# Moving the attention's division and half of its copies between engines, and the first image's token copies and roots to ScalarE

**Trace summary.** One profiled execution on the slowest core, in us unless ns is written; L12 is line 12 of the kernel. 1 busy time (PEld: TensorE's weight loads), 2 busy tenths in 40 slices (PEclk: granted clock), 3 DMA queues, 4 the chain that ended last, 5 costly groups with the idle time before them and its releaser, 6 DMA issues.

```text
span 1011.9 us, 28548 instructions; the slowest of 8 cores (1008.1 to 1011.9 us)
## 1 busy us (share of the span) xinstructions
PE 914.3 (90%) x10800; PEld 612.8 (61%) x10800; DVE 680.1 (67%) x2238; ACT 634.9 (63%) x2055; POOL 235.7 (23%) x169
## 2 busy tenths in 40 slices
PE   2787889999989999999999999999999999999887
PEld 1566646676665655676666655676666656666554
DVE  5574577755778687665787677756778666666662
ACT  3130368656567769666576769765577766777773
POOL 4393000267510000266610000265620000000000
PEclk8697899999999999999999999999999999999997
DMA  7112031211212222211213132201113131212310
GB/s 175 32 36 75 9 67 39 53 46 36 53 53 61 59 68 66 53 37 46 52 35 73 43 89 66 54 15 39 46 29 57 29 76 47 60 53 54 65 28 28
DMA packets 58863, 53.16 MB, mean 53 GB/s; under 512 B 10196, under 2 KB 55960, under 8 KB 58728
## 3 DMA queue, kind: packets, MB, share of 16 engines
q1 hardware_dynamic: 57380, 50.64, 21.0%
q10 hardware_dynamic: 1348, 0.71, 0.4%
HBM read 31.11 MB, written 20.28 MB: 51 GB/s over the span
## 4 chain that ended last, share of the span: by engine, by line
PE 69%; ACT 13%; DVE 8%; issue 6%; POOL 3%; DMA 1%; ACTq 0%; DVEq 0%; POOLq 0%
PE bank L1210 13%; PE bank L1037 9%; PE bank L1199 9%; PE bank L1051 8%; PE bank L1094 8%; PE bank L1176 7%; PE bank L1045 6%; ACT prob L591 4%; ACT probT L600 4%; PE bank L1152 3%; POOL nrm L543 3%; ACT sq L626 3%; DVE prob L996 1%; DVE msc L758 1%; PE bank L1121 1%
## 5 line engine op out<-in xcount | busy, mean ns | idle before, releaser
L600 ACT ACTIVATE probT<-bank 112x512 f32<-112x512 f32 (+1 forms) x296 | 173.6, 587 | 177.6 <-PE bank L1210 177.6
L591 ACT ACTIVATE prob<-msc,nmx 128x196 f32<-128x196 f32 x588 | 264.4, 452 | 24.3 <-DVE nmx L758 15.4
L758 DVE CUSTOM_DVE_ANT_0 msc<-bank,bmask 128x196 f32<-128x196 f32 x588 | 177.0, 356 | 92.9 <-PE bank L1199 91.2
L1210 PE MATMUL bank<-id_s,prob 128*112 128x128 f32 x1176 | 186.4, 281 | 26.3 <-ACT probT L600 23.6
L543 POOL TENSOR_TENSOR nrm<-nrm,nhalf 112x16 f32<-112x16 f32 x56 | 164.8, 2960 | 51.2 <-DVE nrm L935 51.2
L1210 PEld LDWEIGHTS bank<-id_s,prob 128*112 128x112 f32 x1176 | 125.3, 134 | 83.8 <-issue 62.2
L996 DVE TENSOR_TENSOR prob<-prob,rden 128x784 f32<-128x784 f32 x148 | 144.3, 975 | 5.1
L1037 PE MATMUL bank<-xband,qk_s 96*128 96x448 f32 x336 | 140.5, 542 | 0.0
L1199 PE MATMUL bank<-kpad,qwin 32*64 32x196 f32 x2352 | 132.8, 336 | 0.8 <-DVE kpad L824 0.8
L1094 PE MATMUL bank<-wq,xtok 97*112 97x288 f32 x448 | 125.5, 419 | 6.3 <-DVE xT L878 3.7
L1176 PE MATMUL bank<-probT,vring 112*32 112x64 f32 (+1 forms) x4704 | 108.5, 225 | 20.0 <-ACT probT L600 19.6
(11 more groups left out here) (132 smaller groups left out, 991.5 us busy)
## 6 DMA issues: line engine op xcount, KB each, us to landing
vring<-value_map SPq DMA_DIRECT2D x256, 73.5 KB
value_map<-vst SPq DMA_DIRECT2D x56, 168.0 KB
out<-xbuf SPq DMA_DIRECT2D x56, 168.0 KB, 2.1
xbuf<-in_x SPq DMA_DIRECT2D x12, 672.0 KB, 6.1
xbuf<-in_x SPq DMA_DIRECT2D x4, 336.0 KB, 7.7
mask_scratch<-in_table SPq DMA_DIRECT2D x48, 1.5 KB
wq<-in_w1t ACTq DMA_DIRECT2D x2, 192.0 KB
mask_scratch<-bmask SPq DMA_DIRECT2D x1, 294.0 KB
```

The lines of the kernel that those rows point to most:

```text
L591: last = nc.scalar.activation(prob[:, n % PROBS, j, 0:NK], msc[:, n % SCORED, j, :], ACT.Exp, bias=nmx[:, n % SCORED, j:j + 1], scale=-1.0 ...
L600: nc.scalar.activation(probT[:, d % 2, 0:m], psT[0:KA, 0:m], ACT.Copy).then_inc(s_trs.sem, 1)
L758: last = nc.vector.tensor_tensor_reduce(out=msc[:, n % SCORED, j, :], in0=psS[j][:, NK * (n % 2):NK * (n % 2) + NK], in1=bmask[:, pair, :] ...
L1210: last = mm_t(psT[0:KA, 256 * j + 128 * k:256 * j + 128 * k + 128], prob[:, (STEPS * img + d) % PROBS, j, KA * k:KA * k + KA], id_s[:, :])
```

**Timings so far.**

| | us |
|---|---|
| time, median of 3 (lowest to highest) | 1012.72 (1012.67 to 1013.16) |
| the profiled execution's own time | 1013.74 |
| its span, slowest core (of 1008.1 to 1011.9) | 1011.9 |
| TensorE busy (matmul) | 914.3 (90%) |
| VectorE busy | 680.1 (67%) |
| ScalarE busy | 634.9 (63%) |
| GpSimd busy | 235.7 (23%) |

**Computes.**

```python
# x: (32, 192, 56, 56) float32
# layer 0: x = x + L0(gn(x)); 8 heads of 32 channels, each image folded 2 x 2 into 28 x 28 pixels
cn = centers / clip(norm(centers))              # 4 centres of each head and fold (means of 14 x 14)
xn = xf / clip(norm(xf))                        # every token divided by its length
sim = sigmoid(beta + alpha * einsum('bmc,bnc->bmn', cn, xn))
mask = one_hot(argmax(sim, axis=1));  sim = sim * mask
agg = (einsum('bmn,bnc->bmc', sim, vf) + center_values) / (mask.sum(-1) + 1)
out = conv1x1(einsum('bmn,bmc->bnc', sim, agg), W2, b2)
# layer 1: x = x + L1(gn(x)); 6 heads of 32 channels, a 7 x 7 window around every pixel
q, k, v = qkv(gn(x));  q = q * scale            # k and v padded with zeros
attn = softmax(q . k[window] + bias_table, over the 49 places of the window)
out = proj(sum(attn * v[window]))
```

**Change tried.** Three things change. First, the division of the probabilities goes to GpSimd in the steps 24 to 36 and 0 to 10 of every image but the last, and in all steps of the last; VectorE keeps it in steps 11 to 23. The inverted row sums get a second buffer for it. Second, the copy of each step's second turned duo goes from ScalarE to VectorE, except in steps 11 to 31 of images that have a clustering beside them; GpSimd's program becomes a loop over the steps. Third, in the first image ScalarE copies the tokens (the "tok" jobs) and takes the square roots of the lengths of tokens 0 to 3 and 6 of 7, which VectorE then inverts; GpSimd keeps those of 4 and 5. Beside that, most stages of the argmax on VectorE move from after a step's jobs to between its first job and the others.

```diff
--- before.py
+++ after.py
@@ -177,6 +177,9 @@
     by = BY[job[0]]
     if job[0] == "qk" and job[3] == 0 and job[1] == B - 1 and job[2] > 1:
         return "dve"
+
+    if job[0] == "tok" and job[1] == 0:
+        return "act"
     return by if isinstance(by, str) else by[job[3]]
 
 
@@ -185,6 +188,23 @@
 ORDERED = [job for g in sorted(JOBS) for job in JOBS[g]]
 INDEX = {job: n for n, job in enumerate(ORDERED)}
 EMPTIED = {job: sum(emptier(j) == emptier(job) for j in ORDERED[:n + 1]) for n, job in enumerate(ORDERED)}
+
+
+def divider(g):
+
+
+
+
+    return "dve" if g < SS * (B - 1) and CHUNKS <= g % SS < MINIMA[1] else "pool"
+
+
+
+ROOTED = ((0, 4), (6, TT))
+
+
+def copier(g):
+
+    return "act" if g < SS * (B - 1) and CHUNKS <= g % SS < MEAN1 else "dve"
 
 
 def for_scalar(g):
@@ -221,7 +241,7 @@
         prob = sb("prob", [128, PROBS, 2, 2 * KA])
         probT = sb("probT", [KA, 2, 512])
         den = sb("den", [128, 2, 4])
-        rden = sb("rden", [128, 4])
+        rden = sb("rden", [128, 2, 4])
 
         ochan = sb("ochan", [128, 2, BAND])
         bmask = sb("bmask", [128, PAIRS, NK])
@@ -342,6 +362,12 @@
         s_av = Signal("attention_ready", 2 * NBAND)
         s_on = Signal("attention_copied", 3 * NBAND)
 
+        def probabilities(k):
+
+            p = 2 * k % PROBS
+            return prob[:, p:p + 2, :, 0:NK].rearrange("p a b n -> p (a b) n")
+
+        s_length = Signal("lengths_of_the_last_tokens_rooted")
 
         s_job = Signal("side_jobs_filled")
         s_emp = {e: Signal(f"side_jobs_emptied_by_{e}") for e in ("act", "dve")}
@@ -542,8 +568,7 @@
                     q = nrm[:, 32 * c + 16 * h:32 * c + 16 * h + 16]
                     nc.gpsimd.tensor_tensor(q, q, nhalf[0:TOK, 0:1].broadcast_to([TOK, 16]), ALU.pow).then_inc(s_root.sem, 1)
 
-            for img in range(B):
-                inverse_std(img, 0)
+            def centres_and_chunks(img):
 
                 if img == 1:
                     pool.wait_ge(s_rows.sem, 5)
@@ -553,13 +578,34 @@
                 nc.gpsimd.tensor_tensor(rcn[:, :], cn2[:, :], nhalf[0:16, 0:HEADS0], ALU.pow).then_inc(s_crt.sem, 1)
                 if img:
                     chunk(img, 1)
+
+            def rest_of_chunks(img):
+                if img == 0:
+                    for c in range(ROOTED[0][1], ROOTED[1][0]):
+                        inverse_norms(img, c)
+                    return
                 for c in range(2, TT):
-                    if img:
-                        chunk(img, c)
+                    chunk(img, c)
                     inverse_norms(img, c - 2)
                 inverse_norms(img, TT - 2)
                 inverse_norms(img, TT - 1)
-                inverse_std(img, 1)
+
+            for g in range(-SS, END):
+                lay = cluster(g)
+                if lay and lay[1] == MEAN1:
+                    inverse_std(lay[0], 1)
+                if duos(g - 1) and divider(g) == "pool":
+                    k = g - 1
+                    pool.wait_ge(s_rden.sem, k + 1)
+                    four = probabilities(k)
+                    nc.gpsimd.tensor_tensor(four, four, rden[:, k % 2, :, None].broadcast_to([128, 4, NK]), ALU.mult)\
+                        .then_inc(s_norm.sem, 1)
+                if lay and lay[1] == MEAN0:
+                    inverse_std(lay[0], 0)
+                if lay and lay[1] == CENTRE:
+                    centres_and_chunks(lay[0])
+                if lay and lay[1] == CHUNKS:
+                    rest_of_chunks(lay[0])
 
         @block.scalar
         def _(act):
@@ -652,6 +698,10 @@
                     elif gb == 0 and k0 == 0:
                         act.wait_ge(s_frame.sem, 16 * 4)
                     last = nc.scalar.activation(vst[:, gb % 2, k0:k0 + 2, :].rearrange("p n v -> p (n v)"), ps[0:TOK, 0:2 * C], ACT.Copy)
+                elif kind == "tok":
+                    h = job[3]
+                    last = nc.scalar.activation(xT[:, b, 2 * h:2 * h + 2, :].rearrange("p a n -> p (a n)"),
+                                                ps[0:TOK, 0:2 * (C + 1)], ACT.Copy)
                 elif kind == "feat":
                     f = job[3]
 
@@ -674,6 +724,11 @@
 
                             act.wait_ge(s_emp["dve"].sem, EMPTIED["out0", own, 4 * n + 3])
                             squares(own, 2 * PIECES + 2 * n + 1, [(n // 2, 2 * (n % 2) + 1)])
+                for part, (lo, hi) in enumerate(ROOTED):
+                    if g == -SS + COSINES[part]:
+                        act.wait_ge(s_nd.sem, 2 * hi)
+                        nc.scalar.activation(nrm[:, 32 * lo:32 * hi], nrm[:, 32 * lo:32 * hi], ACT.Sqrt)\
+                            .then_inc(s_length.sem, 1)
                 for img, d in turned[0:1]:
                     copy_turned(img, d)
                 for img, d in now[0:1]:
@@ -695,14 +750,16 @@
                     empty(job)
                 for img, d in now[1:2]:
                     exponent(img, d, 0)
-                for img, d in turned[1:2]:
-                    copy_turned(img, d)
+                if copier(g) == "act":
+                    for img, d in turned[1:2]:
+                        copy_turned(img, d)
                 for job in mine[1:2]:
                     empty(job)
                 for img, d in now[1:2]:
                     exponent(img, d, 1)
                 for job in mine[2:]:
                     empty(job)
+
                 if g == -SS + SUMS:
                     scale_query_bias()
                 if lay:
@@ -760,6 +817,11 @@
                         scale=-1.0, scalar=3.0e38, op0=ALU.add, op1=ALU.min, accum_out=nmx[:, n % SCORED, j:j + 1])
                 last.then_inc(s_max.sem, 1)
 
+            def copy_turned(img, d):
+                m = 256 * len(DUOS[d])
+                dve.wait_ge(s_tr.sem, s_tr.at(img, d + 1))
+                nc.vector.tensor_copy(probT[:, d % 2, 0:m], psT[0:KA, 0:m]).then_inc(s_trs.sem, 1)
+
             def shift(img, g):
                 dve.wait_ge(s_rstd.sem, s_rstd.at(img, g + 1))
                 nc.vector.tensor_tensor(nmr[0:HC, g, :], nmean[:, :], rstd[0:HC, g, :], ALU.mult).then_inc(s_nmr.sem, 1)
@@ -784,6 +846,11 @@
                 won, top = by4(mask[:, 128 * lo:128 * hi]), most[:, 0:n]
                 done = 7 * part
                 if stage == "cosines":
+                    if img == 0:
+                        at = ROOTED[part]
+                        dve.wait_ge(s_length.sem, part + 1)
+                        nc.vector.reciprocal(nrm[:, 32 * at[0]:32 * at[1]], nrm[:, 32 * at[0]:32 * at[1]])\
+                            .then_inc(s_root.sem, 2 * (at[1] - at[0]))
                     dve.wait_ge(s_root.sem, s_root.at(img, 2 * hi))
                     dve.wait_ge(s_emp["act"].sem, EMPTIED["feat", img, hi - 1, 3])
                     nc.vector.scalar_tensor_tensor(sims, wide(norms), 1.0e12, sims, ALU.min, ALU.mult).then_inc(s_z.sem, 1)
@@ -877,8 +944,6 @@
                     c, h = job[2:]
                     nc.vector.tensor_copy(xT[:, c, 2 * h:2 * h + 2, :].rearrange("p a n -> p (a n)"), ps[0:TOK, 0:2 * (C + 1)])\
                         .then_inc(done, 1)
-                    if img == 0 and h == 1 and c + 2 < TT:
-                        chunk(c + 2)
                 elif kind == "sums":
                     nc.vector.tensor_scalar(rcnt[:, :], ps[:, C + 1:C + 2], 1.0, None, ALU.add).then_inc(s_rc.sem, 1)
                     dve.wait_ge(s_rc.sem, s_rc.at(img, 1))
@@ -938,6 +1003,16 @@
                 if k == MEAN1 + 1:
                     normal_band(img, 1)
 
+            def amid_jobs(img, k):
+
+                for part in range(2):
+                    if k == MINIMA[part]:
+                        argmax(img, part, "minima")
+                    if k == FIRSTS_OF[part]:
+                        argmax(img, part, "firsts")
+                    if k == MASKS[part]:
+                        argmax(img, part, "masks")
+
             def after_jobs(img, k):
 
                 if k == MEAN0 - 1:
@@ -954,12 +1029,6 @@
                 for part in range(2):
                     if k == COSINES[part]:
                         argmax(img, part, "cosines")
-                    if k == MINIMA[part]:
-                        argmax(img, part, "minima")
-                    if k == FIRSTS_OF[part]:
-                        argmax(img, part, "firsts")
-                    if k == MASKS[part]:
-                        argmax(img, part, "masks")
                 if k == MEAN1 - 1:
                     channel_sums(img, 1)
                 if k == MEAN1:
@@ -987,19 +1056,33 @@
 
                     k = g - 1
                     dve.wait_ge(s_exp.sem, s_exp.at(img, d + 1))
-                    if k:
+                    if k >= 2:
+                        dve.wait_ge(s_norm.sem, k - 1)
+                    nc.vector.reciprocal(rden[:, k % 2, :], den[:, k % 2, :]).then_inc(s_rden.sem, 1)
+                    if divider(g) == "dve":
```

(25 more changed lines are left out.)

**Effect.** Change in run time: -1.2%.

The changed kernel takes 1000.66 us (median; before, 1012.89 us in the same comparison). The ratio is 0.988, with a 95% interval of 0.9868 to 0.9893: faster, by 1.2%. The profiled execution's slowest core has a span of 998.9 us, before 1011.9 us.

The account below looks back on a forecast made before the run. The prediction took TensorE to bound the kernel once the pipeline has filled, with the opening waiting for the first image's norms. 1012.7 - 4 (opening) - 12 (attention) = 996.7 us; it predicted 997 us, range 987 to 1008.

Parts of the forecast that it names:

- 4 us off for the opening: Before the first scores: ten of GpSimd's 14 roots to ScalarE, with table reloads, plus token copies; about 4 us together.
- The first exponential: Opening, after the first part's lengths, the last at 60.1 us: would end at 65.2 instead of 68.8 us.
- the token copies take work from a VectorE that feeds the chunks, worth little either way: Opening, first image: moving the token copies to ScalarE relieves VectorE, with little effect in either direction.
- the second part saves about one more: Opening, second part of the first image's roots and exponentials: about one more us saved.
- about 12 of the 43 us back: Attention after 130 us: TensorE's 23.6 and 19.6 us waits for ScalarE's probability copies shrink by about 12 us.
- nearly all: Attention: nearly all those 23.6 and 19.6 us of waits lie in steps where VectorE now makes the second copy.
- The last image alone: Attention, last image: it alone has 14.7 us of TensorE's waits for ScalarE's copy of the turned probabilities.
- should stay hidden, except behind the centres' chunk: Attention: GpSimd's division, estimated at 2.1 us, delays nothing, except behind the centres' chunk once per later image.
- The strongest way to the other side: Attention: GpSimd's division far longer or slowing VectorE's reads; about 75 turns wait 0.3 us each, 1020 us; slower: chance 0.07.

**Why the time fell inside the range, and why most of my reasons for it were wrong.**

**The main cause of the outcome is the opening.** The first attention scores start at 118.3 us instead of 128.5 (medians of the cores). With the attention's split undone, and the opening's changes and the moved argmax stages left, the kernel takes 998.3 us, 14 us under the kernel before. With the opening undone and the split kept it takes 1010.0 us.

**The forecast took 4 us off for the opening and 12 us for the attention (996.7 us); the total came out at 1000.66, with both terms wrong.** That it lies in the range is luck: the opening was worth about 11 (10.9 with the split undone), a reordering that I gave no term about 3, and the attention's split -2 instead of 12, and these errors nearly cancel.

**The first exponential: the number right, the chain not.** I had it end at 65.2 instead of 68.8 us, by two table loads, the root, its inverse and the cosines behind the last length, at 60.1 us. It runs from 64.50 to 65.3 on the slowest core, and the price of the loads, 1.28 us from a single row, held for all four. But the last of those lengths was ready at 56.0 us, and the load began only at 59.05, when ScalarE had come to it behind its feature jobs; VectorE prepared a chunk ahead of the inverse; and the exponential took 0.81 us where I had 0.60. Nor do the roots alone bring it forward: with only them moved it ended at 68.0 us, later than the 66.7 of before, with only the token copies moved at 66.2, with both at 64.8 (medians of the cores).

**The step that failed in the opening: "the token copies take work from a VectorE that feeds the chunks, worth little either way", and "the second part saves about one more".** The prediction followed one chain, that of GpSimd's roots, and put the copies beside it at nothing. With the roots alone moved the second exponential starts at 82.7 us instead of 84.1, with the token copies alone at 82.9, with both at 74.5. Ahead of that exponential stood two chains, the roots on GpSimd (14 of 2.89 us) and the lengths, which VectorE produces between its token copies: the last length was ready at 80.5 us before, at 81.1 with the roots alone moved, at 75.6 with the copies alone and at 72.5 with both. A change that shortens one chain is bounded by the other. The first scores then moved by 0.1, 0.7 and 10.9 us. With the roots alone two of eight cores did start 5 us earlier (123.3 and 123.5 us); on the six others TensorE, which makes the tokens that VectorE copies, was at half clock for 6.8 or 13.7 us from 73 to 76 us on.

**The step that was missing: the argmax stages.** The change moves them ahead of all but the first of VectorE's emptying jobs. In all three kernels with the split undone the second image takes 229.7 us instead of 231.1, and the whole difference is in step 20 (9.1 us instead of 10.8 in the second image). In the kernel before TensorE waited there for VectorE's token copy, once in each of three images (waits from 130 us on: line, releaser, us in total, times, longest):

```profile
PE bank L1051 <- DVE xT L878: 4.1, 3, 1.4
```

With the split undone that wait is gone. This rests on the traces; the reordering was not run by itself, and the second buffer of the inverted row sums, which these kernels keep too, was not separated from it.

**The step that failed in the attention: "about 12 of the 43 us back".** Three readings stood behind it. The waits lay "nearly all" in steps that the change touches; but 13.5 us of them lie in the steps 11 to 31 of the images beside a clustering, where the copies stay with ScalarE, and they are 13.5 us in the changed kernel too. "The last image alone" had 14.7 us; from its first to its last score matmul it has 12.4, the rest of the window being the end of the image before and the end of the span. And the copy that VectorE takes was priced at ScalarE's 587 ns; on VectorE it takes 682. The direction is right for the last image, where it is the copies that do it. There TensorE's waits for turned probabilities went from 14.0 us with the split undone to 9.4 us, and the image from 167.8 to 161.3 us (with the copies alone 161.5, with the division alone 167.8). First the opening alone, then the changed kernel (core 1 of each; L1259 is the product with the values, L1293 the turn):

```profile
PE bank L1259 <- ACT probT L646: 8.5, 13, 1.0
PE bank L1293 <- ACT probT L646: 3.9, 5, 0.8
PE bank L1293 <- DVE prob L1066: 1.6, 2, 0.8
```

```profile
PE bank L1293 <- ACT probT L646: 5.4, 7, 0.8
PE bank L1259 <- DVE probT L823: 4.0, 11, 0.6
```

It is wrong for the three images beside a clustering, where I read the same wait as the same gain. They took 1.3, 3.1 and 2.3 us more than with the split undone (medians of the cores; on the slowest core 4.1, 3.1 and 4.7 us). Split in the last image alone, the kernel takes 992.2 us, so the split costs 8.5 us in the three others.

**Where it is lost.** I had written that the division "should stay hidden, except behind the centres' chunk". Its length was not the trouble: 1.50 us where I had estimated 2.1. But at the second norm of an image (steps 32 and 33 of its 37) VectorE inverts the row sums late, after the second norm's mean. In the first image of the changed kernel (core 1) GpSimd then does the norm's root, and the division after it; TensorE's next turn (L1293) waits 1.10 us for it, and VectorE's tiny L827 is held for as long as the division runs:

```profile
321.40 0.18 DVE L1061 RECIPROCAL rden<-den 128x4 f32<-128x4 f32 x1
...
321.50 0.66 DVE L823 COPY probT<-bank 112x512 f32<-112x512 f32 x1
321.53 0.69 POOL L549 TENSOR_TENSOR rstd<-veps,half 96x2 f32<-96x2 f32 x1 [7.41 <-DVE veps L913]
...
322.20 1.49 POOL L601 TENSOR_TENSOR prob<-prob,rden 128x784 f32<-128x784 f32 x1
...
322.26 1.45 DVE L827 TENSOR_TENSOR nmr<-nmean,rstd 96x2 f32<-96x2 f32 x1
...
323.74 0.65 PE L1293 MATMUL bank<-id_s,prob 128*112 128x128 f32 x4 [1.10 <-POOL prob L601]
```

A stretch later TensorE is at half clock. The two stretches (columns as in the profile before: PE, PEld, DVE, ACT, POOL busy, then granted clock), changed kernel, then split undone:

```profile
320.00:325.00 5.00, 3.26 (x61) 2.37 (x62) 3.98 (x13) 2.53 (x10) 2.15 (x2) 1.00 0.01 3
325.00:330.00 5.00, 5.00 (x28) 4.54 (x31) 3.55 (x10) 2.26 (x9) 1.67 (x1) 0.66 0.00 0
```

```profile
320.00:325.00 5.00, 3.85 (x64) 3.00 (x65) 3.52 (x17) 3.74 (x13) 0.69 (x1) 1.00 0.01 3
325.00:330.00 5.00, 5.00 (x74) 4.32 (x73) 3.61 (x17) 3.54 (x12) 0.00 (x0) 1.00 0.16 41
```

TensorE was busy for 3.26 us instead of 3.85 in the first, and the granted clock of the next is 0.66 instead of 1.00, that is 3.4 us at 1.2 GHz. Step 33 takes 9.0 us instead of 6.3. The two costs can be told apart: in the three images of the eight cores the step is 7.3 us in the seven cases without the half clock, and 9.0 to 10.3 us in the seventeen with it. So the split costs 1.0 us in this step without the clock, and where the clock falls another 1.7 us or more. Step 9 is longer too, 6.5 us instead of 5.5 in each of the three images: VectorE's scaling of the centres (L996) takes 2.28 us beside GpSimd's division instead of 0.42, and TensorE waits 0.6 us for it. With the division alone moved it is again step 33 that grows (10.3 us in the first image of core 3). With the division kept on VectorE in steps 8, 9, 32 and 33 and the copies moved, the copy came late instead, TensorE waited 1.32 us for it, and the clock fell all the same. In that step either kind of new work behind VectorE's late row sums reaches TensorE.

**The strongest way to the other side named GpSimd's slowing of VectorE, and priced it at 0.3 us on each of 75 turns.** It exists, but at a few places: L827 takes 1.45 us instead of 0.13 to 0.16 in all three images, and the scaling of the centres (L996) 2.28 us instead of 0.42. The copies, which read what TensorE wrote, take 0.68 us beside the division and free of it. What the prediction left out is that division and copies lean on each other. With the opening kept, moving neither gives 998.3 us, the division alone 1006.0, the copies alone 1016.1, both 1000.7. With the copies alone the steps that grow are others, above all 3 and 7 (8.5 and 8.1 us in the first image instead of 6.2 and 5.8): VectorE then has the division and a copy in one step, and TensorE waits for the copy, 7.5 us in the first image instead of 3.3.

What stays open: why the half clock comes on some cores and in some images and not in others of the same kernel, though the wait of 1.10 us ahead of it is the same (image 3 of the changed kernel takes 231.1 us on four cores and 232.7 to 234.4 on the others).

**What to carry to other kernels.**

Before pricing a move on the chain that ended last, ask which chain would end second: here two halves worth 0.1 and 0.7 us alone, at the first scores, are worth 10.9 us together. A wait is not a gain to be had on whichever engine is idle on average; price it in each stage by what else stands in the taking engine's queue in that step, and test a rule that holds for several stages with one stage at a time. A stall of one microsecond on a TensorE that already has gaps can cost a second time through its clock.

**What the runs showed of the hardware.**

- A GpSimd multiplication of two tensors in SBUF (128x784, 1.50 us) holds up some VectorE instructions for its whole length: L827, which reads two tensors from SBUF (0.13 to 0.16 us free, 1.45 us beside it, three of three), L996, which does so too (0.42 and 2.28 us), and two plain scalings of one tensor, L793 (0.50 us, up to 1.68) and L990 (0.28 us, 1.44). In the rows the hold-up stands as the instruction's own time, not as a wait. VectorE's instructions that read PSUM (L896, 0.69 us; L901, 0.68 us) keep their time beside it. This agrees with the page "SBUF — State Buffer" of the Trainium skill, section "Who interferes with whom", by which a VectorE instruction with two SBUF inputs contends with a GpSimd instruction that reads SBUF, and one with at most one SBUF input, outside the two-port modes, does not. Whether L793 and L990, which have one, run in such a mode, no run here shows.
- GpSimd's power operation (112x16, 2.9 us) did not do so: in the kernel before, on core 5, twelve normalisations L736 beside one took 0.50 us, as those without.
- Short losses of the granted clock repeat at the same work: in the profiled executions TensorE has 3.4 or 6.8 us at half clock (on one core 10.2) from 15 to 20 us after the first scores on. In the four kernels with the division on GpSimd beside a clustering it comes again on every core near the end of at least one of these images, and with the copies alone on VectorE mainly 15 to 55 us into an image; with the split undone, or only in the last image, no core shows it between 155 and 950 us.
